# Select operands moved to PSUM, first layer in two matmuls, small loads on other queues in a graph layer with a mixture of experts

## What was changed

The operands `riota` and `sh` of comparison and select are copied to a PSUM bank (once, and once for each block) and read from there; the select of a quarter is one instruction of 128x512 in place of two of 128x256. The first layer is two matmuls of 512 columns in place of four of 256, all of it into `w_ps[1]`, and one SiLU takes it; `e8_s` and `fc0_s` keep two row groups in place of four. The bank for this comes from `e_ps`: `down` now writes to the bank of `up`, with waits for it, and VectorE takes the odd expert ahead of the products of the second quarter. In the first part the small loads leave SyncE's queue for GpSimd's and ScalarE's, GpSimd scales the weights, and the checks and their matmul come behind the normalisation.

```diff
@@ -117,7 +117,7 @@
         router_s = sb("router_s", [P, 2, NE])
         b1_s = sb("b1_s", [P, NE, 2])
         b2_s = sb("b2_s", [NE, D])
-        fc0_s = sb("fc0_s", [96 + 2 * NB, P])
+        fc0_s = sb("fc0_s", [48, P])
         fc1_s = sb("fc1_s", [P, D])
         riota = sb("riota", [P, RANKS])
         jota = sb("jota", [P, JCOLS])
...
@@ -128,7 +128,7 @@
         src_s = [sb(f"src_s{k}", [P, BLK * GT], I32) for k in range(2)]
         sh_s = [sb(f"sh_s{k}", [P, BLK * GT, 4]) for k in range(2)]
         zrow = sb("zrow", [P, CW])
-        e8_s = [sb(f"e8_s{v}", [96 + 2 * NB, CW]) for v in range(2)]
+        e8_s = [sb(f"e8_s{v}", [48, WIN]) for v in range(2)]
 
         src_in = [semw(f"src_in{k}") for k in range(2)]
         sh_in = [semw(f"sh_in{k}") for k in range(2)]
...
@@ -148,9 +148,8 @@
             sp.dma_start(zrow[:, :], z[:, bass.ds(c * CW, CW)].to_broadcast((P, CW))).then_inc(zrow_in, 16)
 
         def load_e8(sp, g, v):
-            for k in range(4):
-                half, h = k // 2, k % 2
-                sp.dma_start(e8_s[v][32 * k:32 * k + 2 * NB, :], e8[bass.ds(g, 1), h, :, half * CW:(half + 1) * CW].rearrange("g f e -> (g f) e")).then_inc(e8_in[v], 16)
+            for h in range(2):
+                sp.dma_start(e8_s[v][32 * h:32 * h + 2 * NB, :], e8[bass.ds(g, 1), h, :, :].rearrange("g f e -> (g f) e")).then_inc(e8_in[v], 16)
 
 
 
...
@@ -213,32 +212,6 @@
                         u, n = p % 4, pair_tiles(p)
                         sp.wait_ge(h_ready, p + 1)
                         sp.dma_start(h_table.rearrange("(t p) d -> p t d", p=P)[:, CT * p:CT * p + n, :], hrow[u][:, 0:n, :]).then_inc(h_out[u], 16)
-                        if p == 2:
-                            sp.dma_start(wsc_s[:, :, :], wsc).then_inc(wl_in, 16)
-                            sp.dma_start(wl2[:, 0, :], w_l20).then_inc(wl_in, 16)
-                            for h in range(2):
-                                sp.dma_start(wl2[(1 - h) * MUL:(2 - h) * MUL, 1, :], w_l21[h * MUL:(h + 1) * MUL, :]).then_inc(wl_in, 16)
-                            sp.dma_start(router_s[:, :, :], router_t).then_inc(wl_in, 16)
-                            sp.dma_start(b1_s[:, :, :], b1).then_inc(wl_in, 16)
-                            sp.dma_start(b2_s[:, :], b2).then_inc(wl_in, 16)
-                        if p == 4:
-                            for k in range(4):
-                                sp.dma_start(fc0_s[32 * k:32 * k + 2 * NB, :], fc0).then_inc(wl_in, 16)
-                            for h in range(2):
-                                sp.dma_start(fc1_s[h * RN:(h + 1) * RN, :], fc1).then_inc(wl_in, 16)
-                        if p == PAIRS // 3:
-                            sp.dma_start(dst_i[:, :], dst[:, 0:NG * GT]).then_inc(base_in, 16)
-                            sp.dma_start(base_b[:, :, :].rearrange("p g j -> p (g j)"),
-                                         bases.rearrange("j g -> (j g)")[None, 0:NG * SUBS].to_broadcast((P, NG * SUBS))).then_inc(base_in, 16)
-                            for j in range(SUBS):
-                                sp.dma_start(ncol_i[j * RANKS:(j + 1) * RANKS, :],
-                                             bases[SUBS + j:SUBS + j + 1, :].to_broadcast((RANKS, NG))).then_inc(base_in, 16)
-                        if p == PAIRS // 2:
-                            for k in range(2):
-                                load_src(sp, k, k)
-                                load_sh(sp, k, k)
-                                load_e8(sp, k, k)
-                            load_z(sp, 0)
                     for u in range(4):
                         sp.wait_ge(h_out[u], 16 * len(range(u, PAIRS, 4)))
 
...
@@ -265,6 +238,29 @@
                         chain.then(pool.iota(off[j * RANKS:(j + 1) * RANKS, :], [[-STEP_NODES, NG]], base=0, channel_multiplier=1,
                                              allow_small_or_imprecise_dtypes=True))
                     pool.sem_inc(off_ready, 1)
+                    pool.wait_ge(x_in[len(LOADS) - 2], 16)
+                    pool.dma_start(dst_i[:, :], dst[:, 0:NG * GT]).then_inc(base_in, 16)
+                    pool.dma_start(base_b[:, :, :].rearrange("p g j -> p (g j)"),
+                                 bases.rearrange("j g -> (j g)")[None, 0:NG * SUBS].to_broadcast((P, NG * SUBS))).then_inc(base_in, 16)
+                    for j in range(SUBS):
+                        pool.dma_start(ncol_i[j * RANKS:(j + 1) * RANKS, :],
+                                     bases[SUBS + j:SUBS + j + 1, :].to_broadcast((RANKS, NG))).then_inc(base_in, 16)
+                    pool.dma_start(wsc_s[:, :, :], wsc).then_inc(wl_in, 16)
+                    pool.dma_start(wl2[:, 0, :], w_l20).then_inc(wl_in, 16)
+                    for h in range(2):
+                        pool.dma_start(wl2[(1 - h) * MUL:(2 - h) * MUL, 1, :], w_l21[h * MUL:(h + 1) * MUL, :]).then_inc(wl_in, 16)
+                    pool.dma_start(router_s[:, :, :], router_t).then_inc(wl_in, 16)
+                    pool.dma_start(b1_s[:, :, :], b1).then_inc(wl_in, 16)
+                    pool.dma_start(b2_s[:, :], b2).then_inc(wl_in, 16)
+                    for h in range(2):
+                        pool.dma_start(fc0_s[32 * h:32 * h + 2 * NB, :], fc0).then_inc(wl_in, 16)
+                    for h in range(2):
+                        pool.dma_start(fc1_s[h * RN:(h + 1) * RN, :], fc1).then_inc(wl_in, 16)
+                    pool.wait_ge(wl_in, 16 * 11)
+                    chain.then(pool.tensor_scalar(wsc_s[:, :, :], wsc_s[:, :, :], float(INV_M * C_S), None, ALU.mult))
+                    chain.then(pool.tensor_scalar(wl2[0:MUL, 0, :], wl2[0:MUL, 0, :], OUT_SCALE, None, ALU.mult))
+                    chain.then(pool.tensor_scalar(wl2[MUL:P, 0, :], wl2[MUL:P, 0, :], OUT_SCALE * INV_SQRT3, None, ALU.mult))
+                    chain.then(pool.tensor_scalar(wl2[:, 1, :], wl2[:, 1, :], OUT_SCALE, None, ALU.mult))
 
                 @block.scalar
                 def _(act):
...
@@ -285,6 +281,11 @@
                         since(act, h_out[u], 16 * (p // 4))
                         act.copy(hrow[u][:, 0:n, :], lin_ps[p % 2][:, 0:n, :]).then_inc(h_ready, 1)
                     deviation(0)
+                    for k in range(2):
+                        load_src(act, k, k)
+                        load_sh(act, k, k)
+                        load_e8(act, k, k)
+                    load_z(act, 0)
                     done = 1
                     for p in range(PAIRS):
                         n = pair_tiles(p)
...
@@ -296,13 +297,6 @@
                         if p > 0:
                             h_of(p - 1)
                     h_of(PAIRS - 1)
-                    act.wait_ge(wl_in, 16 * 13)
-                    act.mul(wsc_s[:, :, :], wsc_s[:, :, :], float(INV_M * C_S))
-                    act.mul(wl2[0:MUL, 0, :], wl2[0:MUL, 0, :], OUT_SCALE)
-                    act.mul(wl2[MUL:P, 0, :], wl2[MUL:P, 0, :], OUT_SCALE * INV_SQRT3)
-                    act.mul(wl2[:, 1, :], wl2[:, 1, :], OUT_SCALE)
-
-
                 @block.tensor
                 def _(pe):
                     pe.wait_ge(pool_const, 1)
...
@@ -324,10 +318,9 @@
                         last.then_inc(tr_ready, 1)
                         if p > 0:
                             lin(p - 1)
-                        if p == PAIRS // 2:
-                            pe.wait_ge(bad_ready, 1)
-                            pe.matmul(flag_ps[0:1, 0:1], bad[:, 4:5], ones[:, 0:1], start=True, stop=True).then_inc(bad_ps, 1)
                     lin(PAIRS - 1)
+                    pe.wait_ge(bad_ready, 1)
+                    pe.matmul(flag_ps[0:1, 0:1], bad[:, 4:5], ones[:, 0:1], start=True, stop=True).then_inc(bad_ps, 1)
 
                 @block.vector
                 def _(dve):
...
@@ -343,20 +336,6 @@
                         for t in range(*LOADS[c]):
                             last = dve.bn_aggr(mv[:, t, :], st[:, t, :])
                         last.then_inc(var_ready, 1)
-                    dve.wait_ge(check_const, 1)
-                    dve.wait_ge(dst_in, 16 * 2)
-                    dve.tensor_copy(base_f[:, :, :], base_i[:, :, :])
-                    chain.then(dve.scalar_tensor_tensor(diff[:, :], dst_a[:, 1:GROUP + 1], 1.0, dst_a[:, 0:GROUP], ALU.mult, ALU.is_lt,
-                                                        accum_out=bad[0:NG, 0:1]))
-                    dve.tensor_tensor(bad[0:NG, 2:3], base_f[:, 0, 0:1], nodes[0:NG, :], ALU.subtract)
-                    chain.then(dve.tensor_tensor(diff[:, 0:SUBS], base_f[:, 1, :], base_f[:, 0, :], ALU.subtract))
-                    chain.then(dve.tensor_reduce(bad[0:NG, 1:2], diff[:, 0:SUBS], AX.X, ALU.max))
-                    dve.tensor_scalar(bad[:, 1:2], bad[:, 1:2], float(RANKS - 1), None, ALU.is_gt)
-                    dve.tensor_scalar(bad[:, 3:4], bad[:, 2:3], float(DRIFT - 1), None, ALU.is_gt)
```

(105 more changed lines are left out.)

## The computation

```python
x = x + gnn(layernorm(x), node_vec1, src, dst, edge_attr_4, edge_attr_8, ...)
x = x + moe(layernorm(x)[None], ...)[0]

# gnn: node features of 256 = 64 scalars and 64 vectors of 3
h0 = x0 @ W_lin1_0 * z * inv_m ; h1 = einsum(x1, W_lin1_1) * z * inv_m
hid = silu(edge_attr_8 @ fc_w0 / sqrt(8))       # first layer, 8 -> 64
w = hid @ fc_w1 / sqrt(64)                      # second layer, 64 -> 256
midA = wA * h0[src] * sh0 ; midB = wB * h0[src] * sh1 ; midC = wC * h1[src] * sh0 ; midD = wD * (h1[src] . sh1) / sqrt(3)
y = segment_sum(mid, dst) / sqrt(16)            # then W_lin2, the self term W_sc and the residual
# moe, for each expert e
h = gelu(tokens @ w1[e] + b1[e]) ; out += combine[:, e] * (h @ w2[e] + b2[e])
```

## Baseline

| what | value |
|---|---|
| time, median of three | 2144.27 us (2143.28 to 2144.36) |
| time of the profiled execution, and its span | 2143.14 us, 2141.4 us |
| busy in the span: TensorE, VectorE, GpSimd, ScalarE | 93%, 80%, 71%, 34% |
| busy from 500 to 1000 us: TensorE, VectorE, GpSimd, ScalarE | 481.52, 417.55, 380.16, 179.83 us |
| gathers: number, mean of one, idle ahead of them | 1564, 968 ns, 532.1 us |
| select (L1171): number, mean of one | 784, 420 ns |
| comparison (L1158), 128x512: mean of one, 1000 to 1168 us | 683 ns |
| VectorE's checks in the first part | from 7.06 us; first statistics at 10.57 us |
| first gather of the second part | 67.97 us |
| last stretch, 2060 to 2142 us: TensorE busy | 73.70 us |

### Its profile

How to read it: one execution, slowest core, us unless ns; L and a number is a source line. 1 busy time by engine, 2 the same in 40 slices (tenths; PEclk the granted TensorE clock), 3 DMA queues, 4 the chain that set the end, 5 groups by cost and what they waited for, 6 DMA issues and landing times.

```text
span 2141.4 us, 58975 instructions
## 1 busy us (share of the span) xinstructions
PE 1989.1 (93%) x22925; PEld 1518.5 (71%) x22925; DVE 1717.6 (80%) x3638; ACT 738.3 (34%) x1176; POOL 1523.6 (71%) x1588
## 2 busy tenths in 40 slices
PE   5567999999999999999999999999999999999998
PEld 5335677677677677677777777777777777777787
DVE  7468887887887877987877987987888888878863
ACT  4211333333333332342332433433333333333423
POOL 1577777777777777777777777777777777777730
PEclk9888899999999999999999999999999999999999
DMA  7745444444444434434434434434434434434420
GB/s 241 266 128 168 124 121 116 129 120 114 128 114 122 125 114 126 125 113 128 125 111 128 125 111 128 125 111 128 124 111 128 126 111 130 123 113 128 121 61 13
DMA packets 130744, 267.99 MB, mean 125 GB/s; under 512 B 38886, under 2 KB 71214, under 8 KB 130254
## 3 DMA queue, kind: packets, MB, share of 16 engines
q0 software_dynamic: 76768, 211.52, 33.9%
q1 hardware_dynamic: 50000, 46.09, 7.1%
q10 hardware_dynamic: 3712, 6.71, 0.9%
HBM read 244.79 MB, written 19.40 MB: 123 GB/s over the span
## 4 chain that ended last, share of the span: by engine, by line
POOL 35%; PE 31%; issue 15%; DVE 14%; DMA 1%; DVEq 1%; POOLq 0%; ACT 0%
POOL xs L778 35%; PE e_ps L567 6%; PE w_ps L951 5%; DVE mid L652 4%; PE pair L481 4%; PE y_ps L660 3%; PE y_ps L658 3%; DVE mid L651 2%; PE pair L524 2%; PE pair L525 1%; DVE sel L1171 1%; PE pair L526 1%; DVE X L641 1%; PE pair L493 1%; DVE mid L650 1%
## 5 line engine op out<-in xcount | busy, mean ns | idle before, releaser
L778 POOL DMA_INDIRECT xs<-h_table,src_s x1564 | 1513.6, 968 | 532.1 <-issue 516.6
L650 DVE TENSOR_TENSOR mid<-w_ps,xs 128x512 f32<-128x512 f32 x392 | 269.8, 688 | 272.8 <-PE w_ps L951 163.8
L951 PE MATMUL w_ps<-fc_s,hid 64*128 64x256 f32 x3136 | 452.4, 408 | 14.1 <-ACT hid L806 14.1
L652 DVE TENSOR_TENSOR mid<-w_ps,xs 128x768 f32<-128x768 f32 x392 | 371.4, 948 | 0.0
L651 DVE TENSOR_TENSOR mid<-w_ps,xs 128x768 f32<-128x768 f32 x392 | 371.4, 947 | 0.0
L567 PE MATMUL e_ps<-w_s,g_s 128*128 128x256 f32 x1448 | 364.6, 396 | 0.6 <-DVE X L641 0.6
L951 PEld LDWEIGHTS w_ps<-fc_s,hid 64*128 64x128 f32 x3136 | 274.7, 189 | 124.3 <-issue 81.7
L660 PE MATMUL y_ps<-mid,sel 128*32 128x128 f32 x9408 | 338.6, 278 | 0.0
L660 PEld LDWEIGHTS y_ps<-mid,sel 128*32 128x32 f32 x9408 | 280.7, 113 | 71.2 <-issue 5.6
L567 PEld LDWEIGHTS e_ps<-w_s,g_s 128*128 128x128 f32 x1448 | 265.1, 193 | 63.6 <-issue 34.9
L806 ACT ACT_TABLE_LOAD x91 | 116.8, 1283 | 560.2 <-PE w_ps L941 547.1
(11 more groups left out here) (134 smaller groups left out, 1839.3 us busy)
## 6 DMA issues: line engine op xcount, KB each, us to landing
xs<-h_table,src_s POOLq DMA_INDIRECT x1564
xnT<-xnT_d SPq DMA_DIRECT2D x25, 256.0 KB
e_s<-in_e SPq DMA_DIRECT2D x392, 16.0 KB
h_table<-hrow SPq DMA_DIRECT2D x24, 256.0 KB, 3.6
xnT_d<-X_all ACTq DMA_DIRECT2D x4, 1536.0 KB
X<-in_x SPq DMA_DIRECT2D x24, 256.0 KB, 3.1
out<-X SPq DMA_DIRECT2D x24, 256.0 KB
X_all<-in_x POOLq DMA_DIRECT2D x6, 896.0 KB, 11.7
```

The lines of the kernel that those rows point to most:

```text
L650: dve.tensor_tensor(mk[:, :, 0:8:7, :], wk[:, :, 0:2, :], x_rows[:, :, None, 0:MUL].to_broadcast((P, n, 2, MUL)), ALU.mult)
L652: return dve.tensor_tensor(mk[:, :, 4:7, :], wk[:, :, 3, None, :].to_broadcast((P, n, 3, MUL)), vec, ALU.mult)
L778: pool.indirect_dma_start(xs[v][:, q, pos, :], None, h_table, bass.IndirectOffsetOnAxis(ap=src_s[half][:, r * GT + q * SUBS + pos:r * GT + ...
L951: last = pe.matmul(w_ps[q % 2][:, par, h, :], hid[v][at, h, q * P:(q + 1) * P], fc1_s[at, :], start=True, stop=True)
```

## On the chip

Slower: a run takes 1.8% more time than it did.

The changed kernel takes 2181.77 us (median of four runs, 2179.56 to 2183.16), the kernel before 2144.32 us on the same chip (also of four): 1.0176 times as long, with an interval of 1.0164 to 1.0188. That is 37.5 us slower. The profiled execution took 2182.13 us, its span is 2180.4 us.

The account below looks back on a forecast made before the run. The prediction took TensorE to bound the steady part. From 2144.3 us it took off 27, 16 and 6 and added 39 and 22, giving 2156 us, slightly slower, range 2120 to 2190.

Parts of the forecast that it names:

- TensorE sets the pace: Steady part: TensorE bounds the kernel, busy for 481.5 of 500 us between 500 and 1000 us.
- The first layer, 39 us added: First layer on TensorE: two 512-column matmuls in two row groups cost 0.4 us more in each of 98 groups, 39 us.
- The wait for the shared pair goes, 27 us: Ahead of the first layer: TensorE's wait for VectorE to be done with the shared PSUM pair goes, saving 27 us.
- The wait for the accumulate, 22 us: Up projection: it waits for VectorE's accumulate in its shared bank, 0.25 us x 90, adding 22 us.
- Half of the wait for the products given back, 16 us: Ahead of the first layer: quicker selects and the earlier accumulate halve TensorE's 22.5 us wait for products, saving 16 us.
- The first part, 6 us: First part: 3.5 us of checks leave the head and ScalarE's 3.48 us stall behind table stores goes; 6 us saved.
- The rival, that the gathers set the pace, for 2110 us: GpSimd's gathers set the pace; operands in PSUM shorten 1564 of them, 36 us, for 2110 us; faster was given 0.35.

## Review

### Why the direction was right and the size was not

The kernel was forecast at 2156 us, 12 us slower, in a range of 2120 to 2190. It took 2181.8 us, 37.5 us slower. The main cause of the measured outcome is that TensorE, which was busy for 481.5 of 500 us, is now held ahead of the up projection by VectorE's accumulate, because up and down share a PSUM bank. That wait alone, added to the kernel before with the accumulate moved ahead, cost 31.7 us; the shared bank on top of the new first layer cost 30.1 us. The second cause is the first layer in two row groups: alone it cost 13.8 us net. The forecast had both costs and their sign. What it had wrong is above all a saving: half of TensorE's wait for the products, 16 us, was to be given back, and none of it was. The price of the accumulate was too low as well, and the saving in the first part did not come from where it was looked for.

**TensorE sets the pace: right.** In every variant its busy time and its waits account for nearly all of the steady part. VectorE fell from 418 to 402 us busy of 500 and the gathers from 968 to 958 ns, and the kernel still got slower.

**The first layer, 39 us added: right.** The prediction took the second layer, which runs two row groups over the same number of columns, as the model for it. The first layer took 0.64 us to the next instruction before and 1.06 us after, 0.42 x 98 = 41 us; with the new first layer alone TensorE's busy time rose from 19.74 to 20.19 us a group. The Trainium skill, "TensorE: Matmul & The Clock Gate", section "Why this matters for your kernels", says that matmuls of small K in distinct row groups run at the same time, with 3.07 times the rate for four. This trace agrees in kind: the four matmuls of 256 columns ended in 0.70 us, the two of 512 columns in 1.13. The Trainium skill's "TensorEngine Tiling (Array Packing)", "Gotcha 1: PSUM Pressure", adds that row groups which run together must write to different banks; by that rule four groups need four banks, and `w_ps[1]` has two. No run here tried four row groups in two banks.

**The wait for the shared pair goes, 27 us: right.** TensorE waited 19.4 us for it from 500 to 1900 us and does not wait for it after. With the new first layer alone the net was 13.8 us, for 39 - 27 = 12 forecast. Part of that closeness is luck: its groups took 18.3 us more, and 4.9 us came back in the first part, where nothing but six small loads less in SyncE's queue was changed.

**The wait for the accumulate, 22 us: the mechanism right, the price too low.** TensorE could have begun the up at once, while VectorE had an accumulate of 0.88 us still ahead of it, and 0.25 us a group was assumed on the ground that some groups have slack. In the changed kernel the wait is 17.7 us over 1400 us, 0.26 us a group, in 28 of about 67 groups: as a wait, 26 us in all and near the forecast, which is partly luck, as the slack was assumed and not counted. Only the longer first layer, which gives VectorE 0.4 us more, leaves that slack: with the bank shared and the first layer as before, TensorE waited in 65 of about 68 groups, 0.78 us each, 50.5 us over 1400, or 73 us over all groups. As a price in time the step was 8 to 10 us too low, since the shared bank cost 32 us by itself, 31.7 us by the wait alone, and 30.1 us on top of the new first layer, for 22. In the kernel with the bank alone the price is less than the wait, because others go: that for the pair (28 us over all groups), that for the normalised rows (8 us), and 12 us of TensorE's busy time, of which 8 us are a higher granted clock by the sums given below.

**Half of the wait for the products given back, 16 us: the step that failed most.** It was 22.5 us over 1400 us before and 24.0 after. No variant moved it down by more than a microsecond: 22.1 with the first layer alone, 22.6 with the bank shared, 21.5 with both, 25.2 with the operands in PSUM as well, 23.1 with the accumulate moved ahead. It comes once in a block of four groups, and every time between 500 and 1900 us, 17 of 17 before and 16 of 16 after, right behind the router, some 20 small operations on VectorE (3.8 us) that put off the products which the first layer waits for. The kernel before, from the router's last operation on:

```profile
560.65 0.18 DVE L634 TENSOR_TENSOR comb<-pick,top 128x16 f32<-128x16 f32 x1
560.75 0.76 DVE L1171 TENSOR_TENSOR sel<-eq,sh_s 128x256 f32<-128x256 f32 x2
...
562.89 0.95 DVE L652 TENSOR_TENSOR mid<-w_ps,xs 128x768 f32<-128x768 f32 x1
...
563.98 0.48 PE L941 MATMUL pair<-e_s,fc_s 16*128 16x256 f32 x2 [1.28 <-DVE mid L652]
```

VectorE had last stood idle at 550.74 us, waiting 0.90 us for the second layer, so that what it gained on earlier selects went into that idle time. From there to the first layer it had two selects, and two times 0.06 us cannot give back half of 1.3 us. That is a reading of the traces; a kernel with the router moved was not tried. The selects in one piece with the operands in PSUM brought 5.1 us in all (2185.87 to 2180.75 us), and the earlier accumulate by itself 2.9 us.

**The first part, 6 us: wrong in its cause.** The second part did start 3.6 us earlier, but it starts 4.9 us earlier with nothing but the new first layer, and with the loads and checks moved as well it is 1.2 us later than with the old first part (64.0 for 62.8 us). ScalarE's stall behind the stores of the table, 3.48 us at 55 us before, did not go; the longest is now at 29 us, while GpSimd issues its loads, and is longer, though the three stalls of 7.1 us in all have become one of 4.4 us:

```profile
29.42 0.59 ACT L282 COPY hrow<-lin_ps 128x512 f32<-128x512 f32 x1 [4.42 <-DMA h_table<-hrow]
```

By time, the changed kernel with the old first part took 1.0183 times the kernel before, the whole change 1.0176: no difference.

**The rival, that the gathers set the pace, for 2110 us: out.** Its mechanism is there, but its saving has nowhere to land. With two SBUF operands the gathers took 972 ns on average, with the operands in PSUM 949 ns in the same kernel otherwise, that is 23 x 1564 = 36 us less work on GpSimd, and the time fell by 5.1 us. GpSimd spent most of the rest waiting for buffers: over 1400 us its wait for the products was 24.4 us in the first of these two kernels and 53.2 us in the second (11.9 us in the kernel before, 44.5 us after the whole change).

The sum by what was measured: first layer 13.8 (with the pair's wait gone and the shorter first part), shared bank on top of it 30.1, operands in PSUM -5.1, gives 38.7 us on one chip (the terms are rounded), for the forecast's 12, 22 and -16; the whole change with the moved loads is 37.5 us on another. What remains open is a part of the clock: the mean granted clock fell from 0.979 to 0.973, and in their profiled executions it is the kernels with two row groups that have 0.973 to 0.975.

### What to carry to other kernels

On an engine that is busy for 96% of the time, a new wait for another engine's last result costs time in every round even where it takes the place of other waits (0.75 us of wait a group cost 0.33 us here), so size it from the timeline, as the start that would be possible against the end of the producer in its own order, and take no slack on trust. A wait gets shorter only by work that stands between the producer's own last idle time and the result: count the operations there, not those of the whole round. A bank that is won by folding two producers into one is paid for by the order of their consumers; test it with the one wait line alone, before the data are moved. And many small matmuls in separate row groups are a saving that is lost when the groups are merged: count the columns that run one after the other, not the instructions.

### What the runs showed of the hardware

**VectorE with two SBUF operands slows GpSimd's gathers.** Counted over the timelines, 76 of 1564 gathers took more than 1.1 us before and 93 in the kernel with both edits and the operands in SBUF; with the operands of comparison and select in PSUM there were 15, with the same work. The lines of the gather, min/median/max in ns, first of the kernel before, then of the one with the operands in PSUM and the old first part, show that the median is the same:

```profile
L778 POOL DMA_INDIRECT xs<-h_table,src_s x1564: 942/946/1456, 68.0 to 2056.8; - x196
```

```profile
L776 POOL DMA_INDIRECT xs<-h_table,src_s x1564: 940/946/1359, 62.6 to 2068.1; - x196
```

Gathers under a comparison took 1.03 us on average before and 0.96 us with `riota` in PSUM; the products, which read one PSUM operand and one from SBUF, leave a gather at 0.95. The Trainium skill, "SBUF — State Buffer", section "SBUF: two separate sides", says that a VectorE operation with two SBUF inputs and a GpSimd operation that reads SBUF exclude each other from a shared port. The traces agree that it is the second SBUF input that counts, but the gathers are held far less than a whole comparison of 0.68 us each time: of 129 that overlapped one before, 27 took more than 1.1 us, and the median was 0.95 (9 of 123 with `riota` in PSUM). The cost is some hundredths of a microsecond on average and up to 0.5 us at worst.

With the whole change the median gather takes 954 ns and the mean is 958; why it is longer than with the old first part, by 8 ns and 9 ns, is open.

**TensorE's clock fell behind some of its waits for the products.** In the changed kernel a first layer waited for the products, and the next down took 3.29 us for the usual 1.99:

```profile
1065.46 1.13 PE L931 MATMUL w_ps<-e_s,fc_s 16*128 16x512 f32 x4 [1.36 <-DVE mid L644]
...
1068.08 3.29 PE L559 MATMUL pair<-w_s,g_s 128*128 128x256 f32 x8
```

In 20 us stretches the granted clock is 0.91 there and about 1.00 around it, a short time at 1.2 for 2.4 GHz. The sum of (1 - clock) x 20 us over the stretches from 300 us on is 12.4 us before, 18.0 with the new first layer alone, 19.0 after, and 4.6 with the shared bank alone. The length of a wait does not decide it: with the new first layer alone the falls stand beside waits of 1.3 us, while with the wait for the accumulate added to the kernel before, waits of up to 1.5 us left the clock at 1.00 in every stretch from 300 to 2080 us. Why is open. Some 6 us of the first layer's cost go with the clock; this is a sum of readings, not an experiment.
